# W1's halves kept in two places and split in mid-layer; input rows loaded at the slot's head; moments ahead of the turned h's low half

## The diff under test

W1's rounded and low halves get two places, used in turn by layers. The split of the next layer's W1 moves from the layer's border into the slots of the fifth and sixth graph of the layer before, one half of W1's rows in each: ScalarE rounds it behind the exponentials and GpSimd subtracts it behind `affine2`. The semaphores count two steps for each weight. SyncE issues `load_first` ahead of `load_residual`, at the head of the slot, and not behind the mask's load. VectorE does the third tile's dot products ahead of `h_lo`, GpSimd's split of x waits for three tiles of dot products and not two, and in layer three the moments of the outer norm's first pair go ahead of `h_lo` as well.

```diff
--- before.py
+++ after.py
@@ -35,6 +35,7 @@
 UNIT = 16
 F1_BANKS = 3
 G_RING = 4
+SPLIT_AT = 4
 AGG_AFTER = (2, 3, 7, 7)
@@ -115,8 +116,8 @@
         beta2_bc = sb("beta2_bc", [P, L, D])
         b1_col = sb("b1_col", [P, L, FT])
         w_stage = sb("w_stage", [P, DT * F])
-        w1_hi = sb("w1_hi", [P, DT, F], F32R)
-        w1_lo = sb("w1_lo", [P, DT, F], F32R)
+        w1_hi = sb("w1_hi", [P, 2, DT, F], F32R)
+        w1_lo = sb("w1_lo", [P, 2, DT, F], F32R)
         w2_hi = sb("w2_hi", [P, FT, D], F32R)
         w2_lo = sb("w2_lo", [P, FT, D], F32R)
@@ -267,6 +268,10 @@
             return u.graph16
+        def splits_next_w1(u):
+            return u and not last(u) and 0 <= u.graph16 // UNIT - SPLIT_AT < DT
         def slots(slot):
@@ -288,8 +293,8 @@
                 elif n:
                     before = n - 1 if n < 3 else n - 2
-                    sp.wait_ge(w_hi_set, before + 1)
-                    sp.wait_ge(w_lo_set, before + 1)
+                    sp.wait_ge(w_hi_set, 2 * (before + 1))
+                    sp.wait_ge(w_lo_set, 2 * (before + 1))
                 layer, second = divmod(n, 2)
                 sp.dma_start(staged(n), (w2 if second else w1)[layer].rearrange("(k p) f -> p k f", p=P))\
                     .then_inc(w_in[second], 16)
@@ -354,7 +359,7 @@
                 source = node_rows(x_rows, u.graph16 * (N // UNIT))
                 two_before = u.at - UNIT
                 if u.first_of_layer():
-                    sp.wait_ge(w_lo_set, 2 * L)
+                    sp.wait_ge(w_lo_set, 4 * L)
                 else:
                     sp.wait_ge(stored, two_before)
@@ -403,6 +408,8 @@
                     load_weights(2 * v.layer + 1)
                 if n and not n.is_first():
                     load_rows(n)
+                if prev and last(prev):
+                    load_first(prev)
                 if v:
                     load_residual(v)
                 if v and v.is_first():
@@ -415,8 +422,6 @@
                     store_mask(w)
                 if n and not n.is_first():
                     load_mask(n)
-                if prev and last(prev):
-                    load_first(prev)
                 if old and last(old):
                     store(old)
                 if prev and not last(prev):
@@ -432,11 +437,16 @@
         def _(pool):
             tt = nc.gpsimd.tensor_tensor
-            def weight_lo(n):
-                hi, lo = (w2_hi, w2_lo) if n % 2 else (w1_hi, w1_lo)
-                pool.wait_ge(w_hi_set, n + 1)
-                tt(lo[:, :, :], staged(n), hi[:, :, :], ALU.subtract).then_inc(w_lo_set, 1)
+            def weight2_lo(layer):
+                pool.wait_ge(w_hi_set, 4 * layer + 4)
+                tt(w2_lo[:, :, :], staged(2 * layer + 1), w2_hi[:, :, :], ALU.subtract).then_inc(w_lo_set, 2)
+            def weight1_lo(layer, d):
+                pool.wait_ge(w_hi_set, 4 * layer + d + 1)
+                tt(w1_lo[:, layer % 2, d, :], staged(2 * layer)[:, d, :], w1_hi[:, layer % 2, d, :], ALU.subtract)\
+                    .then_inc(w_lo_set, 1)
             def self_loops(u):
                 for t in range(NT):
@@ -548,7 +558,7 @@
                 if old and last(old):
                     scale3(old, 0)
                 if u and u.first_of_layer() and u.layer > 0:
-                    weight_lo(2 * u.layer + 1)
+                    weight2_lo(u.layer)
                 if w and w.layer == 0:
                     self_loops(w)
                 if prev:
@@ -561,7 +571,7 @@
                 if old and last(old):
                     scale3(old, 1)
                 if v and v.is_first():
-                    weight_lo(1)
+                    weight2_lo(0)
                 if v:
                     rstd_of(v.at, 0, moments1, mv1, var1, rstd1, rstd1_set, 4)
                 if prev:
@@ -570,14 +580,14 @@
                     residual3(prev, 0)
                 if v:
                     rstd_of(v.at, 1, moments1, mv1, var1, rstd1, rstd1_set, 4)
-                if v and v.first_of_layer() and v.layer > 0:
-                    weight_lo(2 * v.layer)
                 if v and n:
-                    pool.wait_ge(dotted, n.at + steps(4, 2 * NT))
+                    pool.wait_ge(dotted, n.at + steps(6, 2 * NT))
                 if w:
                     split_x(w)
                 if prev:
                     affine2(prev, 1)
+                if splits_next_w1(u):
+                    weight1_lo(u.layer + 1, u.graph16 // UNIT - SPLIT_AT)
                 if prev and last(prev):
                     residual3(prev, 1)
@@ -586,14 +596,20 @@
         @block.scalar
         def _(act):
-            def weight_hi(n):
-                hi = w2_hi if n % 2 else w1_hi
-                act.wait_ge(w_in[n % 2], 16 * (n // 2 + 1))
-                if n > 1:
-                    act.wait_ge(ff_done if n % 2 else hid_done, n // 2 * B * UNIT)
-                nc.scalar.activation(hi[:, :, :], staged(n), ACT.Copy).then_inc(w_hi_set, 1)
+            def weight2_hi(layer):
+                act.wait_ge(w_in[1], 16 * (layer + 1))
+                if layer:
+                    act.wait_ge(ff_done, layer * B * UNIT)
+                nc.scalar.activation(w2_hi[:, :, :], staged(2 * layer + 1), ACT.Copy).then_inc(w_hi_set, 2)
+            def weight1_hi(layer, d):
+                act.wait_ge(w_in[0], 16 * (layer + 1))
+                if layer > 1:
+                    act.wait_ge(hid_done, (layer - 1) * B * UNIT)
+                nc.scalar.activation(w1_hi[:, layer % 2, d, :], staged(2 * layer)[:, d, :], ACT.Copy)\
+                    .then_inc(w_hi_set, 1)
             def mask(u):
@@ -700,7 +716,7 @@
                     normalize3(old, 0)
                     normalize3(old, 1)
                 if u and u.first_of_layer() and u.layer > 0:
-                    weight_hi(2 * u.layer + 1)
+                    weight2_hi(u.layer)
                 if v:
                     prob_hi(v, 0)
                     prob_hi(v, 1)
@@ -719,9 +735,7 @@
                     if u and old and last(old) and k == 2:
                         normalize3(old, 0)
                 if v and v.is_first():
-                    weight_hi(1)
-                elif v and v.first_of_layer():
-                    weight_hi(2 * v.layer)
+                    weight2_hi(0)
                 if w:
                     leaky(w)
                     split_x(w)
@@ -729,6 +743,8 @@
                     normalize3(old, 1)
                 if w:
                     exps(w)
+                if splits_next_w1(u):
+                    weight1_hi(u.layer + 1, u.graph16 // UNIT - SPLIT_AT)
                 if v:
                     h_hi(v, 0)
                     h_hi(v, 1)
@@ -744,7 +760,7 @@
                 if k == 0:
                     pe.wait_ge(ht_lo_set, u.at + UNIT)
                     if u.first_of_layer():
-                        pe.wait_ge(w_lo_set, 2 * u.layer + 1)
+                        pe.wait_ge(w_lo_set, 4 * u.layer + 2)
                 if k >= F1_BANKS or u.has_before():
                     free = k - F1_BANKS
@@ -752,9 +768,10 @@
                         free = max(j for j in range(FT) if j % F1_BANKS == k) - FT
                     pe.wait_ge(hid_set, u.at + steps(free + 1, FT))
                 cols = slice(k * P, (k + 1) * P)
+                w1 = u.layer % 2
                 terms = [(w, ht, d) for d in range(DT) for w, ht in ((w1_hi, ht_hi), (w1_hi, ht_lo), (w1_lo, ht_hi))]
                 for n, (w, ht, d) in enumerate(terms):
-                    mm = nc.tensor.matmul(ps_hid[k % F1_BANKS][:, :], w[:, d, cols], ht[:, d, :],
+                    mm = nc.tensor.matmul(ps_hid[k % F1_BANKS][:, :], w[:, w1, d, cols], ht[:, d, :],
                                           start=(n == 0), stop=(n == len(terms) - 1))
                 mm.then_inc(hid_done, steps(1, FT))
@@ -804,7 +821,7 @@
                 pair, half = divmod(t, 2)
                 if t == 0 and u.first_of_layer():
-                    pe.wait_ge(w_lo_set, 2 * u.layer + 2)
+                    pe.wait_ge(w_lo_set, 4 * u.layer + 4)
                 if t == 0 and next_unit:
                     pe.wait_ge(y1_set, next_unit.at + steps(2, NT))
@@ -997,9 +1014,9 @@
             def split_first_weights():
                 dve.wait_ge(w_in[0], 16)
-                v_.tensor_copy(w1_hi[:, :, :], staged(0)).then_inc(w_hi_set, 1)
-                dve.wait_ge(w_hi_set, 1)
-                v_.tensor_tensor(w1_lo[:, :, :], staged(0), w1_hi[:, :, :], ALU.subtract).then_inc(w_lo_set, 1)
+                v_.tensor_copy(w1_hi[:, 0], staged(0)).then_inc(w_hi_set, 2)
+                dve.wait_ge(w_hi_set, 2)
+                v_.tensor_tensor(w1_lo[:, 0], staged(0), w1_hi[:, 0], ALU.subtract).then_inc(w_lo_set, 2)
             def third_sum(u, pair):
@@ -1079,14 +1096,14 @@
                     scale1(v, 1)
                     scale1(v, 0)
                 if n:
-                    dots(n, 0)
-                    dots(n, 1)
```

(8 more changed lines are left out.)

## The program it belongs to

```python
def layernorm(x, gamma, beta):
    mu = jnp.mean(x, axis=-1, keepdims=True)
    var = jnp.var(x, axis=-1, keepdims=True)
    return (x - mu) * jax.lax.rsqrt(var + EPS) * gamma + beta
mask = adjacency_matrix.astype(jnp.float32) + jnp.eye(n, dtype=jnp.float32) > 0
x = node_features
for l in range(3):
    si = x @ attn_w[l, :d]
    sj = x @ attn_w[l, d:]
    scores = si[:, :, None] + sj[:, None, :] + attn_b[l]
    scores = jnp.where(scores >= 0, scores, 0.2 * scores)
    scores = jnp.where(mask, scores, -jnp.inf)
    attn = jax.nn.softmax(scores, axis=-1)
    agg = jnp.einsum('bij,bjd->bid', attn, x)
    h = layernorm(x + agg, g1[l], beta1[l])
    ff = jax.nn.gelu(h @ W1[l] + b1[l], approximate=False) @ W2[l] + b2[l]
    x = layernorm(h + ff, g2[l], beta2[l])
# around it: out = layernorm(input + x), without scale and shift
```

## Baseline

| | |
|---|---|
| time before, median of 3 runs | 1606.02 us (1601.42 to 1607.28) |
| profiled execution, own time | 1606.18 us |
| its span | 1604.4 us, mean granted TensorE clock 0.987 |
| TensorE (PE) busy | 1536.2 us, 96% |
| VectorE (DVE) busy | 1305.7 us, 81% |
| ScalarE (ACT) busy | 1231.2 us, 77% |
| GpSimd (POOL) busy | 953.2 us, 59% |

### Its profile

One profiled execution on the slowest core, in us unless ns is written; L12 is line 12 of the kernel. 1 busy time (PEld: TensorE's weight loads), 2 busy tenths in 40 slices (PEclk: granted clock), 3 DMA queues, 4 the chain that ended last, 5 costly groups with the idle time before them and its releaser, 6 DMA issues. The chain is left out here.

```text
span 1604.4 us, 34700 instructions
## 1 busy us (share of the span) xinstructions
PE 1536.2 (96%) x10560; PEld 1412.1 (88%) x10560; DVE 1305.7 (81%) x3646; ACT 1231.2 (77%) x2095; POOL 953.2 (59%) x1457
## 2 busy tenths in 40 slices
PE   3899999999999999999999999989999999999995
PEld 3899999999999889999999999989988898988985
DVE  5788878878887788878878887878888997888975
ACT  4788878888887777877877787777878887887854
POOL 3356465656655566455555545465676766776767
PEclk9899999999999999999999999999999999999998
DMA  7523223323321321122112111311222122211211
GB/s 233 149 95 119 80 92 118 108 80 117 110 77 54 109 90 58 63 77 70 67 54 93 54 67 54 119 53 63 84 81 79 67 93 80 93 67 67 73 61 53
DMA packets 72939, 137.12 MB, mean 85 GB/s; under 512 B 7216, under 2 KB 44976, under 8 KB 72752
## 3 DMA queue, kind: packets, MB, share of 16 engines
q1 hardware_dynamic: 72752, 134.90, 25.2%
HBM read 101.33 MB, written 33.55 MB: 84 GB/s over the span
## 5 line engine op out<-in xcount | busy, mean ns | idle before, releaser
L821 PE MATMUL ps_acc<-w_hi,hid_hi 128*128 128x256 f32 x1536 | 443.1, 288 | 20.3 <-DVE h L969 18.3
L821 PE MATMUL ps_acc<-w_hi,hid_lo 128*128 128x256 f32 x1536 | 437.7, 285 | 0.0
L821 PE MATMUL ps_acc<-w_lo,hid_hi 128*128 128x256 f32 x1536 | 434.3, 283 | 0.0
L663 ACT ACTIVATE hid<-ps_hid,b_col 128x512 f32<-128x512 f32 x384 | 261.6, 681 | 118.1 <-PE ps_hid L757 118.0
L983 DVE TENSOR_TENSOR hid_lo<-hid,hid_hi 128x512 fp32r<-128x512 f32 x384 | 278.2, 744 | 47.8 <-ACT hid_hi L670 46.6
L757 PE MATMUL ps_hid<-ht_hi,w_hi 128*128 128x512 f32 x768 | 315.9, 411 | 0.0
L821 PEld LDWEIGHTS ps_acc<-w_hi,hid_hi 128*128 128x128 f32 x1536 | 292.3, 190 | 24.2 <-DVE h L969 21.5
L757 PE MATMUL ps_hid<-ht_hi,w_lo 128*128 128x512 f32 x768 | 304.4, 396 | 0.0
L757 PE MATMUL ps_hid<-ht_lo,w_hi 128*128 128x512 f32 x768 | 304.4, 396 | 0.0
L821 PEld LDWEIGHTS ps_acc<-w_lo,hid_hi 128*128 128x128 f32 x1536 | 295.4, 192 | 0.0
L821 PEld LDWEIGHTS ps_acc<-w_hi,hid_lo 128*128 128x128 f32 x1536 | 291.1, 190 | 0.0
(11 more groups left out here) (74 smaller groups left out, 3335.3 us busy)
## 6 DMA issues: line engine op xcount, KB each, us to landing
adj_t<-in_adj SPq DMA_DIRECT2D x16, 1024.0 KB, 6.5
x_mid<-x_new SPq DMA_DIRECT2D x32, 512.0 KB, 3.0
x_t<-x_mid SPq DMA_DIRECT2D x32, 512.0 KB, 4.3
no_edge<-masks SPq DMA_DIRECT2D x32, 512.0 KB, 3.3
x_res<-x_mid SPq DMA_DIRECT2D x32, 512.0 KB, 5.1
x_t<-in_x SPq DMA_DIRECT2D x16, 512.0 KB, 5.0
masks<-no_edge SPq DMA_DIRECT2D x16, 512.0 KB, 3.0
x_res<-in_x SPq DMA_DIRECT2D x16, 512.0 KB, 5.7
```

Of the source, the lines that this page charges most:

```text
L663: nc.scalar.activation(hid[:, k % G_RING, :], ps_hid[k % F1_BANKS][:, :], ACT.Gelu, bias=b1_col[:, u.layer, k:k + 1]).then_inc(hid_set, st ...
L821: mm = nc.tensor.matmul(ps_acc[pair][:, half * D:(half + 1) * D], g[:, k, cols], w[:, k, :], start=(n == 0), stop=(n == len(terms) - 1))
```

## Measured

New time over old: 0.983, so faster.

The kernel after takes 1577.8 us (median of four runs, 1577.64 to 1579.73) and the kernel before 1605.28 us (median of four runs). The ratio is 0.983, with a 95% interval of 0.981 to 0.986: faster by 27.5 us or 1.7%, which is clear of the spread of the runs. The profiled executions have spans of 1576.2 and 1604.4 us, and their mean granted clock rose from 0.987 to 0.993.

The account below looks back on a forecast made before the run. TensorE was taken to bound the kernel, with idle time and low clock left to win. Gains of 12 us at the borders and 13 us in layer three, less about 1 us of collisions, gave 1582 us; range 1574 to 1594 us.

Parts of the forecast that it names:

- The borders: At both layer borders, moving W1's low half off the chain to h saves about 5.9 us each, 12 us in all.
- Layer three: Input rows issued at the slot's head stop h waiting for them in layer three: 13 us gained.
- two prices: In layer three, 10 of the 11.9 us of TensorE's waits for h, and 3 us for the clock.
- The rest of the change: On VectorE, third dots and moments ahead of the turned h's low half fill idle time and cost nothing.
- The way to the other side: Moments wait for GpSimd's residual in 14 slots, delaying the next hidden layer 3 us each: 1624 us; slower 0.04.
- New collisions: Between GpSimd and VectorE, new collisions cost about 1 us.

## Review

### Why the prediction was right, and which terms were mis-sized

The main cause is that TensorE, which sets the pace with 31.5 us of work a slot, stops for h in its feeds once where it had stopped 15 times. It had stopped for two reasons, one of GpSimd's and one of SyncE's order, and the change took both away: the two border slots fell from 37.70 and 37.50 us to 31.54 us each, and layer three from 458.7 to 441.9 us.

- **The borders, forecast 12 us, measured 12.0 us.** The forecast was that W1's low half on GpSimd holds VectorE's centring of h, and that TensorE's wait for h and a stretch of low clock follow. With the two places and the mid-layer split alone the two border slots took 31.54 us each. With the undivided subtraction put back beside the centring, but in mid-layer, the centring was held again for about as long as the subtraction ran, TensorE waited 3.7 and 3.4 us, and the kernel took 9.5 us more. So it is the collision of the two instructions, and the second place matters because it lets the split move to where it meets nothing; no run tried another spot in the border's slot with one place. That the gain is 12.0 us to the tenth is in part luck: with only the early rows, or only VectorE's new order, the unchanged border slots took 36.4 to 36.5 us in their profiles, which makes some 10 us for both and not 12.

  The centring held reads two operands from SBUF (y and the scale). VectorE's split of the turned probabilities, whose first operand is in PSUM, took at most 0.69 us in every one of its 192 instances in the kernel after, those beside the half subtractions among them. The Trainium skill (SBUF — State Buffer, section Who interferes with whom) says that a VectorE instruction with two SBUF inputs contends with a GpSimd instruction that reads SBUF, that the ports they share are an exclusive lock, and that the order of issue decides which of them blocks. The trace agrees: the centring began 0.17 us after the subtraction of 4.68 us, took 4.80 us and ended 0.29 us behind it.

  The one wait for h that is left, of 1.8 us, is the same collision again. In the slot of the 46th unit no further unit comes in, so GpSimd doesn't wait for dot products; its split of x then falls beside a centring, of which one takes 2.61 us and not its usual 0.48 us, and the slot is 33.26 us long. The kernel before loses the same there. GpSimd's and VectorE's timelines of this slot in the kernel after:

```profile
1494.40 2.50 POOL L460 TENSOR_TENSOR x_lo<-x_t,x_hi 128x1024 fp32r<-128x1024 f32 x1
1496.84 1.61 POOL L506 TENSOR_TENSOR x_new<-x_new,g_bc 128x256 f32<-128x256 f32 x2
1498.41 1.79 POOL L513 TENSOR_TENSOR x_new<-x_new,beta_bc 128x256 f32<-128x256 f32 x2
...
1494.17 3.00 DVE L976 SCALAR_TENSOR_TENSOR h<-y,mv,g_bc 128x256 f32<-128x256 f32 x2
1497.10 0.86 DVE L986 SCALAR_TENSOR_TENSOR h<-ps_acc,rstd,beta_bc 128x256 f32<-128x256 f32 x2
1497.89 1.73 DVE L986 SCALAR_TENSOR_TENSOR h<-h,rstd,beta_bc 128x256 f32<-128x256 f32 x2
```

  The last two lines are one operation beside GpSimd's work: with its first operand in PSUM (ps_acc) two take their usual 0.86 us, with that operand in SBUF (h) two take 1.73 us, where two alone take 0.87 us.

- **Layer three, forecast 13 us, measured 16.8 us in the profiled executions.** The forecast was that the input rows, issued behind the mask's load, hold GpSimd's third residual, and h's variance queues behind it. With the early load alone, GpSimd's 32.3 us of waits for the rows were gone, and layer three was 15.4 us shorter. The queue shows in GpSimd's and VectorE's timelines of the kernel before:

```profile
1191.76 1.65 POOL L512 TENSOR_TENSOR adj_t<-x_new,adj_t 128x256 f32<-128x256 f32 x2 [3.52 <-DMA adj_t<-in_x]
1193.37 0.19 POOL L456 TENSOR_TENSOR var<-mv,eps_t 128x2 f32<-128x2 f32 x1
1193.70 0.70 POOL L458 TENSOR_TENSOR rstd<-var,neg_half 128x2 f32<-128x2 f32 x1
...
1191.46 1.35 DVE L959 SCALAR_TENSOR_TENSOR h<-y,mv,g_bc 128x256 f32<-128x256 f32 x2
1194.49 0.87 DVE L969 SCALAR_TENSOR_TENSOR h<-ps_acc,rstd,beta_bc 128x256 f32<-128x256 f32 x2 [1.68 <-issue]
```

  The late residual (L512) lengthens a centring as well (1.35 us for two, where two alone take 0.87 us), but VectorE then stands for 1.68 us until GpSimd's variance and its root (L458, done at 1194.40) are there: the queue, not the collision, sets the end here.

  (The forecast had the rows arrive some 10 us earlier; measured from the slot's first load they were issued 19 us earlier.) The forecast's two prices held: 10 us for the waits (measured 11.9 to 1.8, so 10.1) and 3 us for the low clock (TensorE was busy 33.31 and 33.34 us in the two slots with low clock, and 31.8 us in other slots with a wait: 1.5 us each). What it left out is a third term: each wait costs more than the idle time that the trace shows. A slot with one wait of 1.92 us and full clock was 33.74 us long, 2.2 us over the 31.53 us of the slot without it, and TensorE's busy time was 31.82 and not 31.53 us. About 0.28 us a wait, for the 12 waits that went, make 3.4 us, and 10.1 + 3.0 + 3.4 = 16.5 us. Here it is in TensorE's timeline of the kernel before:

```profile
1193.10 0.28 PE L821 MATMUL ps_acc<-w_lo,hid_hi 128*128 128x256 f32 x1
1193.22 0.28 PE L821 MATMUL ps_acc<-w_hi,hid_lo 128*128 128x256 f32 x1
1195.42 0.38 PE L821 MATMUL ps_acc<-w_hi,hid_hi 128*128 128x256 f32 x1 [1.92 <-DVE h L969]
1195.64 0.28 PE L821 MATMUL ps_acc<-w_lo,hid_hi 128*128 128x256 f32 x1
1195.76 0.28 PE L821 MATMUL ps_acc<-w_hi,hid_lo 128*128 128x256 f32 x1
```

  Matmuls start every 0.12 us here and overlap. The wait counts from the end of the last (1193.50) to the next start; the 0.16 us from when the next one would have started (1193.34) to that end, and the 0.10 us by which the next one starts late (1195.42 to 1195.64) count as busy and are lost all the same.

- **The rest of the change, forecast to cost nothing, cost nothing that was measured.** The third dots, the moments and GpSimd's longer wait alone gave a ratio of 0.9994 (0.998 to 1.000). What they add once the rows come early was not run: layer three took 443.3 us with the early rows alone and 441.9 us with everything. The way to the other side that the prediction named, the moments waiting for GpSimd's residual, didn't occur, with the rows late or early.

- **New collisions, forecast 1 us, weren't seen.** The slots in which the halves now run stayed at 31.5 us. The two mis-sizings, 3.8 us too little in layer three and 1 us too much here, explain why the kernel came out at 1577.8 us, some 4 us under the forecast of 1582 us.

- **The parts alone add to more than the whole.** W1's part alone gained 15.6 us and the early rows alone 16.4 us, together 32 us, where all gave 27.5 us. W1's part alone left layer three's waits for h (10.1 us), but in its profile without a low clock behind any; and with the early rows alone the untouched border slots took 36.4 and 36.5 us where they had been 37.7 and 37.5 us, at the same wait of 3.2 us. So low clock came and went where the wait stayed. On top of the early rows, W1's part with the new order is worth 11.2 us (1588.99 to 1577.8), and on top of W1's part the early rows with the new order are worth 12.1 us (1589.85 to 1577.8). What decides how much low clock follows a wait was not settled.

### What to carry to other kernels

Where one engine sets the pace, look for its few idle times, and price each from slot to slot (from one recurring instruction to the next), not from the idle column: here a wait of 1.9 us cost 2.2 us, and one of 3.2 us cost up to 6.2 us with its low clock. When an instruction takes ten times its usual length, look at what runs on the other engines at that moment: a long GpSimd subtraction beside a VectorE operation with two SBUF operands held it from end to end, and moving the subtraction, in halves, beside operations that take one operand from PSUM was free. On a queue that issues in program order, put a load whose buffer is free ahead of those that wait late in the slot; the consumer here was two engines away from the one that stood.

### What the runs showed of the hardware that was not expected

The low clock behind a wait isn't a function of that wait's length. Taken as TensorE's busy time in the slot over the 31.82 us of a slot with a wait at full clock, a wait of 3.2 us at the first border was followed by 2.7 us of loss (34.49 us), one of 3.7 us in mid-layer by 2.4 us (34.26 us), the same 3.2 us by only 1.4 us with the rows loaded early (33.20 us), and one of 3.4 us by none (31.79 us, clock 1.00); yet in layer three a wait of 1.7 us had a low clock behind it (clock 0.95, slot of 35.06 us) and one of 1.9 us had none (33.74 us). This is also a likely source of the spread of the kernel before (1601.42 to 1607.81 us over all its runs), which has 15 waits for h in its profile, beside 1577.64 to 1579.73 us for the kernel after, which has one. The granted clocks on record point the same way: of 13 runs of the kernel before, the three fastest (1601.65 to 1602.50 us) had 0.989 to 0.990 and the ten others (1604.44 to 1607.81 us) 0.987 to 0.988. No run tested it.
